# A two-layer graph network: the first normalisation done on a transposed copy of the input

### Which function is being tuned?

```python
h = relu(layernorm(x))                                   # step 1, per row of x
deg = sum(adj, -1); agg = (adj @ h) / max(deg, EPS)
x = x + relu(concat([h, agg], 2) @ W.T)                  # layer 0
h = relu(layernorm(x))
H = (adj != 0); w = adj[0]
conv(v, W, b) = Dn * (H @ (Be * (H.T @ (v @ W.T)))) + b  # Dn = 1/(H @ w), Be = 1/column sums of H
g = layernorm(relu(conv(h, W1, b1))) * gamma + beta      # 256 -> 512
x = x + h + conv(g, W2, b2)                              # 512 -> 256
```

### Which lines change?

The host also passes x transposed, and each step loads a graph's xT beside its x. TensorE no longer transposes z1; it transposes the column of means, read as if repeated 128 times, for each of the two chunks, so that every partition of half a PSUM bank holds the row of 256 means. VectorE subtracts that row from xT (one operation of 128x512, after agg and before conv1 in its order), and hT_hi and hT_lo are the split relu of this zT in SBUF. ScalarE makes hT_hi later in its order, after q_hi. The factor rstd, a positive number for each row, is left out of hT and applied when Q and V leave PSUM: by the scale operand of ScalarE's two copies and by the scalar of VectorE's V_lo operation. GpSimd no longer computes the negated mean.

```diff
                     sp.dma_start(x_s[far.slot][:, :, :], x_v[far.index()]).then_inc(x_loaded[far.slot], 16)
+                    sp.dma_start(xT_s[far.slot][:, :, :], xT_v[far.index()]).then_inc(xT_loaded[far.slot], 16)
...
-                    pool.tensor_tensor(nm1[:, :], mv1[:, :, 0], neg_one[:, :], ALU.mult).then_inc(ve1_ready, 1)
...
+                    act.wait_ge(rstd1_ready, ahead.count(1))
                     act.wait_ge(QV_ready, ahead.count(NC, c + 1))
-                    act.activation(V_hi[:, c, 0:F], ps_QV[c][:, F:2 * F], ACT.Copy)
-                    act.activation(Q1[:, c, :], ps_QV[c][:, 0:F], ACT.Copy).then_inc(QV_copied, 1)
+                    act.activation(V_hi[:, c, 0:F], ps_QV[c][:, F:2 * F], ACT.Copy,
+                                   scale=rstd1[ahead.slot][:, c:c + 1])
+                    act.activation(Q1[:, c, :], ps_QV[c][:, 0:F], ACT.Copy,
+                                   scale=rstd1[ahead.slot][:, c:c + 1]).then_inc(QV_copied, 1)
...
-                if ahead.exists:
-                    act.wait_ge(T_ready, ahead.count(1))
-                    act.activation(hT_hi[:, :, :], ps_T, ACT.Relu).then_inc(hT_hi_ready, 1)
                 if done.exists:
                     for c in range(NC):
                         act.wait_ge(qf_ready, done.count(NC, c + 1))
                         act.activation(q_hi[:, c, :], q[:, c, :], ACT.Copy).then_inc(q_hi_ready, 1)
                 elif b.exists:
                     w2_hi()
+                if ahead.exists:
+                    act.wait_ge(zT_ready, ahead.count(1))
+                    act.activation(hT_hi[:, :, :], zT[:, :, :], ACT.Relu).then_inc(hT_hi_ready, 1)
...
+                def low_V(c):
+
+                    dve.wait_ge(QV_copied, ahead.count(NC, c + 1))
+                    dve.scalar_tensor_tensor(out=V_lo[:, c, :], in0=ps_QV[c][:, F:2 * F],
+                                             scalar=rstd1[ahead.slot][:, c:c + 1], in1=V_hi[:, c, 0:F].bitcast(F32),
+                                             op0=ALU.mult, op1=ALU.subtract).then_inc(V_lo_ready, 1)
...
+                def centre_xT():
+
+                    dve.wait_ge(xT_loaded[ahead.slot], ahead.dma_count())
+                    dve.wait_ge(mean1_ready, ahead.count(1))
+                    dve.tensor_tensor(zT[:, :, :], xT_s[ahead.slot][:, :, :],
+                                      ps_mean1.unsqueeze(1).to_broadcast([P, NC, N]),
+                                      ALU.subtract).then_inc(zT_ready, 1)
...
                     i.then_inc(agg_ready, 1)
+                if ahead.exists:
+                    if first.exists:
+                        dve.wait_ge(hT_lo_ready, first.count(1))
+                    centre_xT()
                 if ahead.exists and not b.exists:
                     relu_hT_low()
...
-                if far.exists:
-
-                    dve.wait_ge(rstd1_ready, far.count(1))
-                    if ahead.exists:
-                        dve.wait_ge(T_ready, ahead.count(1))
-                    for c in range(NC):
-                        i = dve.tensor_scalar(z1[:, c, :], x_s[far.slot][:, c, :], nm1[:, c:c + 1],
-                                              rstd1[:, c:c + 1], ALU.add, ALU.mult)
-                    i.then_inc(z1_ready, 1)
...
-                    pe.wait_ge(z1_ready, ahead.count(1))
-                    for f in range(NC):
-                        for c in range(NC):
-                            i = pe.transpose(ps_T[:, f, part(c)], z1[:, c, part(f)], ident[:, :])
-                    i.then_inc(T_ready, 1)
+                    pe.wait_ge(mv1_ready, ahead.count(1))
+                    for c in range(NC):
+                        i = pe.transpose(ps_mean1[:, part(c)], mv1[:, c, 0:1].to_broadcast([P, P]), ident[:, :])
+                    i.then_inc(mean1_ready, 1)
```

More of the change, by code:

```diff
@@ L38, in dma_count, with gnn_two_layers_kernel @@
         return self.round * 16 + 16 * (self.off // 2 + 1)
-def gnn_two_layers_kernel(nc, x, adjT, WabT, W1T, b1, gamma, beta, W2T, b2, out):
+def gnn_two_layers_kernel(nc, x, xT, adjT, WabT, W1T, b1, gamma, beta, W2T, b2, out):
     B, N, F = x.shape
@@ L61, in gnn_two_layers_kernel @@
     x_v = x.rearrange("b (c p) f -> b p c f", p=P)
+    xT_v = xT.rearrange("b (c p) n -> b p c n", p=P)
     adjT_v = adjT.rearrange("b (c p) n -> b p c n", p=P)
@@ L96, in gnn_two_layers_kernel @@
         stats1, mv1 = sb("stats1", [P, NC, 6]), sb("mv1", [P, NC, 2])
-        ve1, nm1, rstd1 = sb("ve1", [P, NC]), sb("nm1", [P, NC]), sb("rstd1", [P, NC])
-        z1 = sb("z1", [P, NC, F])
+        ve1 = sb("ve1", [P, NC])
+        rstd1 = [sb(f"rstd1_{i}", [P, NC]) for i in range(2)]
+        xT_s = [sb(f"xT_s{i}", [P, NC, N]) for i in range(2)]
+        zT = sb("zT", [P, NC, N])
         hT_hi, hT_lo = sb("hT_hi", [P, NC, N], F32R), sb("hT_lo", [P, NC, N], F32R)
@@ L131, in chunks @@
             return t[:, :].rearrange("p (c n) -> p c n", c=NC)
-        ps_uT, ps_T, ps_y = chunks(bank[0]), chunks(bank[3]), chunks(bank[5])
+        ps_uT, ps_y = chunks(bank[0]), chunks(bank[5])
+        ps_mean1 = bank[3][:, 0:N]
         ps_R = [bank[1], bank[2]]
@@ L144, in gnn_two_layers_kernel @@
         x_loaded = [sem(f"x_loaded{i}") for i in range(2)]
+        xT_loaded = [sem(f"xT_loaded{i}") for i in range(2)]
         adj_loaded = [sem(f"adj_loaded{i}") for i in range(2)]
@@ L148, in gnn_two_layers_kernel @@
                  "wab_hi_ready wab_ready w1_hi_ready w1_ready w2_scaled w2_sums_ready w2_centred w2_hi_ready w2_ready "
-                 "T_ready QV_ready R_ready A_ready uT_ready w1out_ready gT_ready q_ready y_ready "
+                 "mean1_ready QV_ready R_ready A_ready uT_ready w1out_ready gT_ready q_ready y_ready "
                  "adj_hi_ready QV_copied uT_hi_ready B_hi_ready g_ready hT_hi_ready gT_hi_ready A_hi_ready "
@@ L154, in gnn_two_layers_kernel @@
                  "stats2_ready mv2_ready hT_lo_ready A_lo_ready Drec_ready Dn_ready h2_hi_ready qf_ready "
-                 "adj_lo_ready w_lo_ready ve1_ready rstd1_ready z1_ready ve3_ready rstd3_ready ve2_ready rstd2_ready "
+                 "adj_lo_ready w_lo_ready ve1_ready rstd1_ready zT_ready ve3_ready rstd3_ready ve2_ready rstd2_ready "
                  "norm2_ready x1b_ready h2_lo_ready q_lo_ready ypart_ready").split()
@@ L159, in gnn_two_layers_kernel @@
          wab_hi_ready, wab_ready, w1_hi_ready, w1_ready, w2_scaled, w2_sums_ready, w2_centred, w2_hi_ready, w2_ready,
-         T_ready, QV_ready, R_ready, A_ready, uT_ready, w1out_ready, gT_ready, q_ready, y_ready,
+         mean1_ready, QV_ready, R_ready, A_ready, uT_ready, w1out_ready, gT_ready, q_ready, y_ready,
          adj_hi_ready, QV_copied, uT_hi_ready, B_hi_ready, g_ready, hT_hi_ready, gT_hi_ready, A_hi_ready,
@@ L165, in gnn_two_layers_kernel @@
          stats2_ready, mv2_ready, hT_lo_ready, A_lo_ready, Drec_ready, Dn_ready, h2_hi_ready, qf_ready,
-         adj_lo_ready, w_lo_ready, ve1_ready, rstd1_ready, z1_ready, ve3_ready, rstd3_ready, ve2_ready, rstd2_ready,
+         adj_lo_ready, w_lo_ready, ve1_ready, rstd1_ready, zT_ready, ve3_ready, rstd3_ready, ve2_ready, rstd2_ready,
          norm2_ready, x1b_ready, h2_lo_ready, q_lo_ready, ypart_ready) = (s[n] for n in names)
@@ L202, in step @@
                     if first.exists:
+                        sp.wait_ge(zT_ready, first.count(1))
                         sp.wait_ge(x1_ready, first.count(1))
                     sp.dma_start(x_s[far.slot][:, :, :], x_v[far.index()]).then_inc(x_loaded[far.slot], 16)
+                    sp.dma_start(xT_s[far.slot][:, :, :], xT_v[far.index()]).then_inc(xT_loaded[far.slot], 16)
                     if first.exists:
@@ L267, in step @@
                     pool.wait_ge(mv1_ready, far.count(1))
-                    pool.tensor_tensor(ve1[:, :], mv1[:, :, 1], eps_ln[:, :], ALU.add)
-                    pool.tensor_tensor(nm1[:, :], mv1[:, :, 0], neg_one[:, :], ALU.mult).then_inc(ve1_ready, 1)
+                    pool.tensor_tensor(ve1[:, :], mv1[:, :, 1], eps_ln[:, :], ALU.add).then_inc(ve1_ready, 1)
                     pool.wait_ge(ve1_ready, far.count(1))
-                    pool.tensor_tensor(rstd1[:, :], ve1[:, :], neg_half[:, :], ALU.pow).then_inc(rstd1_ready, 1)
+                    if first.exists:
+                        pool.wait_ge(V_lo_ready, first.count(NC))
+                    pool.tensor_tensor(rstd1[far.slot][:, :], ve1[:, :], neg_half[:, :], ALU.pow).then_inc(rstd1_ready, 1)
                 if b.exists:
@@ L458, in relu_hT_low @@
                     dve.wait_ge(hT_hi_ready, ahead.count(1))
-                    dve.scalar_tensor_tensor(out=hT_lo[:, :, :], in0=ps_T, scalar=0.0, in1=hT_hi[:, :, :].bitcast(F32),
-                                             op0=ALU.max, op1=ALU.subtract).then_inc(hT_lo_ready, 1)
+                    dve.scalar_tensor_tensor(out=hT_lo[:, :, :], in0=zT[:, :, :], scalar=0.0,
```

(21 more changed lines are left out.)

### What does the profiler show before the change?

How to read it: one execution, slowest core, us unless ns; L and a number is a source line. 1 busy time by engine, 2 the same in 40 slices (tenths; PEclk the granted TensorE clock), 3 DMA queues, 4 the chain that set the end, 5 groups by cost and what they waited for, 6 DMA issues and landing times.

```text
span 513.5 us, 11307 instructions
## 1 busy us (share of the span) xinstructions
PE 493.6 (96%) x3368; PEld 455.6 (89%) x3368; DVE 420.3 (82%) x1382; ACT 369.1 (72%) x972; POOL 280.2 (55%) x496
## 2 busy tenths in 40 slices
PE   5879999999999999999999999999999999999975
PEld 5668999999999999999999999999999999999974
DVE  4588898888889888888988888898888888988753
ACT  2758777777877777787777778777777787777653
POOL 2366555656655565665556566555656655565541
PEclk8899999999999999999999999999999999999998
DMA  8101121110111111011111101111110111110001
GB/s 243 44 1 43 62 63 58 44 60 22 61 61 61 61 41 61 21 61 61 61 61 41 61 21 61 61 61 61 41 61 21 61 61 61 61 41 22 21 22 41
DMA packets 27915, 27.40 MB, mean 53 GB/s; under 512 B 1920, under 2 KB 27264, under 8 KB 27904
## 3 DMA queue, kind: packets, MB, share of 16 engines
q1 hardware_dynamic: 27904, 27.27, 16.3%
HBM read 18.88 MB, written 8.39 MB: 53 GB/s over the span
## 4 chain that ended last, share of the span: by engine, by line
PE 91%; ACT 3%; DVE 3%; DMA 1%; issue 1%; POOL 1%; SPq 0%; POOLq 0%; DVEq 0%
PE bank L591 83%; PE bank L683 5%; PE bank L646 3%; DMA WabT_raw<-WabT 1%; DVE z L580 1%; ACT gT_hi L336 0%; ACT W2g L311 0%; ACT squares L401 0%; DVE W2c L426 0%; DVE uT_lo L435 0%; DVE Wab_lo L420 0%; ACT uT_hi L340 0%; DVE h_lo L435 0%; ACT beta_bc L312 0%; ACT Wab_hi L303 0%
## 5 line engine op out<-in xcount | busy, mean ns | idle before, releaser
L361 ACT ACTIVATE g<-g 128x512 f32<-128x512 f32 x64 | 40.6, 634 | 68.7 <-DVE g L446 68.7
L591 PE MATMUL bank<-W_hi,gT_hi 128*128 128x256 f32 x256 | 72.8, 284 | 2.3 <-DVE A_lo L453 1.4
L591 PE MATMUL bank<-W_hi,gT_lo 128*128 128x256 f32 x256 | 72.5, 283 | 0.0
L591 PE MATMUL bank<-W_lo,gT_hi 128*128 128x256 f32 x256 | 72.4, 283 | 0.0
L253 POOL TENSOR_TENSOR ve<-mv,eps_ln 128x2 f32<-128x2 f32 x32 | 6.2, 195 | 105.3 <-DVE mv L510 105.3
L446 DVE SCALAR_TENSOR_TENSOR g<-bank,Dn,b_bc 128x512 f32<-128x512 f32 x64 | 48.0, 751 | 17.7 <-PE bank L591 17.0
L591 PE MATMUL bank<-Wab_hi,hT_hi 128*128 128x512 f32 x128 | 53.6, 419 | 3.8 <-DVE hT_lo L459 3.8
L591 PE MATMUL bank<-W_hi,uT_hi 128*128 128x512 f32 x128 | 50.6, 395 | 2.5 <-DVE uT_lo L435 2.5
L591 PEld LDWEIGHTS bank<-W_hi,gT_hi 128*128 128x128 f32 x256 | 48.3, 189 | 4.1 <-DVE A_lo L453 1.6
L435 DVE TENSOR_TENSOR uT_lo<-bank,uT_hi 128x512 fp32r<-128x512 f32 x32 | 22.1, 691 | 36.2 <-ACT uT_hi L340 36.2
L248 POOL TENSOR_TENSOR q_lo<-q,q_hi 128x256 fp32r<-128x256 f32 x64 | 45.9, 739 | 10.0 <-ACT q_hi L354 10.0
(11 more groups left out here) (112 smaller groups left out, 1795.5 us busy)
## 6 DMA issues: line engine op xcount, KB each, us to landing
x_s<-x SPq DMA_DIRECT2D x32, 256.0 KB, 2.7
adjT_s<-adjT SPq DMA_DIRECT2D x32, 256.0 KB, 3.0
out<-y SPq DMA_DIRECT2D x32, 256.0 KB, 2.2
WabT_raw<-WabT SPq DMA_DIRECT2D x1, 512.0 KB, 6.0
W1T_raw<-W1T SPq DMA_DIRECT2D x1, 512.0 KB, 7.3
W2T_raw<-W2T SPq DMA_DIRECT2D x1, 512.0 KB, 8.2
b_bc<-b SPq DMA_DIRECT2D x1, 256.0 KB, 5.6
b_bc<-b SPq DMA_DIRECT2D x2, 128.0 KB, 6.2
```

Source lines behind the costliest of these rows:

```text
L361: act.activation(g[:, c, :], g[:, c, :], ACT.Relu, accum_out=gsum[:, c:c + 1]).then_inc(g_ready, 1)
L591: i = pe.matmul(out_[:, 0:rhs.shape[-1]], lhsT, rhs, start=n == 0, stop=n == len(pairs) - 1)
```

### How long did it take before?

| | before |
|---|---|
| time, median of three runs | 514.68 us (511.07 to 514.92) |
| profiled execution: span (the page gives no other time for it) | 513.5 us |
| TensorE matmul busy | 493.6 us, 96% of the span |
| VectorE busy | 420.3 us, 82% |
| ScalarE busy | 369.1 us, 72% |
| GpSimd busy | 280.2 us, 55% |
| chain that ended last, by engine | TensorE 91%, ScalarE 3%, VectorE 3%, DMA 1% |
| mean granted TensorE clock | 0.988 of full speed |
| load of x (256 KB a graph), issue to landing | 2.7 us |

### What was predicted before the run?

The prediction took TensorE as the bound, busy 96% of the span and holding 91% of the chain of waits. Sum: 514.7 - 5.8 (transposes) + 1.0 (late rounds) - 0.7 (prologue) = 509.2 us, range 504.0 to 514.0.

### What happened to the run time?

The edit hardly moved the run time (-0.41%).

| | before | after |
|---|---|---|
| time, median of 20 runs each | 514.5 us (511.07 to 515.68) | 511.82 us (510.83 to 513.95) |
| ratio to before, 95% interval | 1 | 0.9959 (0.9946 to 0.9972) |
| profiled execution: time, span | span 513.5 us | 510.99 us, 509.2 us |
| TensorE matmul busy | 493.6 us | 487.3 us |
| round in the steady part | 14.946 us | 14.854 us |

A forecast was written before the change was run, and what follows sets the result against it.

The forecast's parts named there:

- The price of a transpose: TensorE, each graph: four transposes take 0.36 us, so dropping two gives back about 0.18 us, 5.8 us over 32 graphs.
- What TensorE meets next: TensorE before QV: arrives 0.18 us earlier, at 309.32, with hT_lo ending at 309.27, so 0.05 us to spare.
- The gap of VectorE: VectorE between agg and conv1: centring of 0.69 us fills a 0.58 us wait for TensorE; hT_lo slips about 0.12 us.
- The 1 us charged for late rounds: Steady rounds: 1 us added for rounds where hT_lo is not ready when TensorE arrives.
- The slower case: VectorE: centring misses its gap, TensorE waits some 0.45 us before every QV, 14 us in all, about 523 us; slower by over 1% 0.07.
- The other new work: ScalarE and VectorE: scaling by rstd rides on copies already there, and the V_lo halves have room; no time charged.
- The prologue: Start of the kernel: normalisation leaving the chain saves up to 3 us, centring and Relu cost 1.3, loads 1; net about -0.7 us.
- The earlier loads: Prologue: two loads of 256 KB go ahead of Wab and the other weights, costing about 1 us.

### Why was the prediction wrong: the two transposes were hiding a wait for B_lo?

The measured outcome is 0.41% faster, 2.7 us, against a forecast of 5.5 us. The main cause of its size: leaving out two transposes frees 0.215 us of TensorE a round, but the next product needs B_lo (HT times the low half of Be, one of its operands), which ScalarE makes behind uT_hi and finishes about 0.1 us too late, so that the round falls by only 0.092 us, from 14.946 to 14.854 us. With B_lo made ahead of uT_hi as the only further edit, the round was 14.730 us, 0.216 us below before and so the whole of two transposes, and the ratio 0.9885 (0.9868 to 0.9902).

- **The price of a transpose.** I took 0.36 us for four, from the first transpose's start to the next product's, 0.09 us each, and so 5.8 us for two in each of 32 graphs. By the starts of the weight loads four take 0.43 us, two 0.21 and one 0.11, so the price is 0.108 us each. The step was a little low. Had nothing else come up, the rounds alone would have given 28 x 0.215 = 6 us. The Trainium skill (TensorE: Matmul & The Clock Gate, section LDWEIGHTS) gives a weight load as its columns divided by 1.2, in ns; for 128 columns that makes 107 ns, an estimate, and the spacing of 0.108 us here agrees; that the weight load is what sets the spacing is not shown.
- **What TensorE meets next: the step that failed.** The sum let the price of two transposes through in every round: it assumed that TensorE, once early, stays early until hT_lo (needed by QV, six microseconds on), and looked at that wait alone. Directly behind the transposes stands a wait for B_lo. So the term of 5.8 us came to 28 x 0.092 = 2.6 us. In the kernel before B_lo ended 0.16 us before its product's weight load (303.28 against 303.44), so at most 0.16 us of the 0.215 could come through, less the time from the end of an operation to the load it releases (0.04 us in the round read after the change). That is 0.12 us; 0.12 us came at this place (0.31 for 0.43 us), of which the whole round kept 0.092. These rows were in the trace of before. The proof is that making B_lo first brings the rest, that the same order did nothing for the kernel with four transposes (0.9992), and that the kernel before with two transposes left out, and nothing else changed, has the same short saving (14.844 us).
- **The gap of VectorE.** The centring was put at 0.69 us and took 0.68; it was to fill a gap of 0.58 us, and hT_lo was to be ready in time. Right: it ended 0.32 us before the weight load that needs it. The 1 us charged for late rounds was not used. The slower case, a PSUM operand repeated over two chunks that misses the gap, did not occur. (By its own rows its wait would have been 0.69 - 0.17 = 0.52 us, since 0.17 us lie between 309.15 and 309.32, and not 0.45.)
- **The other new work.** The scaled copies were said to be free. ScalarE's V_hi copies went from 0.373 to 0.460 us and VectorE's V_lo from 0.417 to 0.476 us (medians), yet with four transposes again the round was 14.960 us, 0.014 us above that of before. Right for the rounds; in the prologue they cost 0.3 us (below).
- **The prologue.** Its terms were a saving of up to 3 us, 1.3 us for the centring and Relu behind the split of Wab, and 1 us for the earlier loads, net -0.7 us. The chains of the two profiled executions, from the split of Wab to the fourth graph's transposes, give each term. The saving came: from ScalarE's h to those transposes the chain took 24.98 to 49.18 us before and 26.93 to 48.23 us after, 2.9 us less. The first centring cost 1.4 us (hT_lo ends at 12.08, not at 10.71 us). The earlier loads cost nothing: ScalarE began on Wab at 7.77 us after and at 7.78 us before. But the sum counted the centring once, and the second graph's stands in the chain too, behind the first graph's agg: from the products with adj to adj_hi it took 2.67 us before (17.45 to 20.12) and 4.17 us after (18.00 to 22.17), 1.5 us more. The copies and V_lo between QV and those products cost 0.3 us more. The fourth graph's transposes did begin 0.94 us earlier, but the first QV's twelve products took 4.38 us after and 5.50 us before, at 0.50 of full clock for a shorter time. Without these 1.1 us the prologue would be about 0.2 us longer, an estimate from these rows, and not 0.7 us shorter.

### What carries over to other kernels?

When work leaves the bottleneck engine's stream, list every semaphore wait that stands between it and the next place of interest, and compare the end of each producer with the start of its consumer in the trace; as long as the producer does not move earlier too, the smallest distance is the most that the removal can give, whatever its price. Here a wait of 0.1 us, shorter than the overlap of two pipelined matmuls (a row of 0.27 us, the next start 0.11 us behind), appeared in no table of waits, and was read from the starts of the weight loads. When such a wait turns up, look whether its producer sat idle just before: here ScalarE had idled 0.58 us ahead of uT_hi, and one reordering on it turned 0.41% into 1.15%. The next wait may stand close behind: with B_lo first and one of the two transposes taken away, the round fell by only 0.027 of 0.11 us, since TensorE then waited for hT_lo.

### What did the runs show of the hardware?

VectorE and GpSimd got in each other's way when both worked from SBUF. In the steady rounds hT_lo, which reads both of its inputs from SBUF after the change, took 0.69 us, with GpSimd idle. In the prologue of the version that centres the first graph before the split of Wab it took 1.75 us: it began 0.05 us behind GpSimd's adj_lo of 1.26 us and ended 0.54 us after adj_lo did. The old hT_lo read one input from PSUM and took 0.68 us at the same place of the prologue, beside the same adj_lo. The Trainium skill (SBUF — State Buffer, section "Who interferes with whom") says that a VectorE instruction with two SBUF inputs contends with a GpSimd instruction that reads SBUF, and calls the port pair that they share an exclusive lock. The trace agrees in direction and nearly in size: a wait for the end of adj_lo and then 0.69 us would end 0.15 us later than measured. So moving an operand from PSUM to SBUF, as this change does with zT, lengthened an operation by 1 us where GpSimd was at work; in the steady rounds it did not: in the round read above GpSimd sits idle from 303.32 to 306.78 us, and hT_lo runs from 305.85 to 306.54.

A very small operation met the same: in the prologue of the changed kernel VectorE's cnt of 128x2 started at 12.78 us, beside adj_lo, took 0.46 us where it otherwise takes 0.16 to 0.17, and ended 0.03 us after adj_lo.
